# Full attention on one core: scores issued a step ahead, and one ring of three score banks instead of two banks and a separate one

### Which function is being tuned?

```python
# first attention: not causal
scores = jnp.einsum('bhtd,bhsd->bhts', q, k) * scale
attn = jax.nn.softmax(scores.astype(jnp.float32), axis=-1).astype(q.dtype)
y = jnp.einsum('bhts,bhsd->bhtd', attn, v)
# second attention: causal
scores = jnp.einsum('bhqd,bhkd->bhqk', q, k)
causal = jnp.tril(jnp.ones((s, s), dtype=bool))
scores = jnp.where(causal, scores, -jnp.inf)
attn = jax.nn.softmax(scores / jnp.sqrt(jnp.float32(hd)), axis=-1)
ctx = jnp.einsum('bhqk,bhkd->bhqd', attn, v)
```

### What does the change do?

Scores are issued one step ahead of the exponential: in step s TensorE makes the scores of step s+1 (at a group's end those of the next group's first step), and adds the values of step s itself. The two chunk banks and the bank for turned tiles become one ring of three banks, used in a fixed order by chunks, turned outputs and turned maxima. Chunks are spread over the steps by their widths. A step's values are made in two halves of the queries where the step is full, with a chunk between them, and the waits are placed ahead of runs of matmuls. The copy of an output from PSUM moves from VectorE to ScalarE, and turning and dividing the outputs moves a step or more later, past the group's end for the second half. The maxima's DMAs are issued one step earlier, and TensorE waits for them at the head of the last step instead of at the next group's. The back edge of TensorE's loop carries a hint.

```diff
-        p_s = ctx.enter_context(nc.psum_tensor(f"{tag}_ps", [P, 2, 2, CH], F32))
-        p_m = ctx.enter_context(nc.psum_tensor(f"{tag}_pm", [P, 2, CH], F32))
+        p_s = ctx.enter_context(nc.psum_tensor(f"{tag}_ps", [P, PAIRED, 2, CH], F32))
+        p_r = ctx.enter_context(nc.psum_tensor(f"{tag}_pr", [P, 3, CH], F32))
         p_o = ctx.enter_context(nc.psum_tensor(f"{tag}_po", [P, CH], F32))
-        p_t = ctx.enter_context(nc.psum_tensor(f"{tag}_pt", [P, 4, GH, 32], F32))
...
-        per_step = -(-NC // (NS - 3))
+        room = [CH - c0 for _, _, c0 in steps[:NS - 3]]
+        need = [width + 64 for *_, width in chunks]
+        first_chunk, done, k = [0], 0, 0
+        for s in range(NS - 3):
+            while k < NC and (done + need[k] / 2) * sum(room) <= sum(need) * sum(room[:s + 1]):
+                done += need[k]
+                k += 1
+            first_chunk.append(k if s < NS - 4 else NC)
+        first_chunk += [NC] * 3
+
+        ring = []
+        for s in range(NS):
+            ring += [("chunk", k) for k in range(first_chunk[s], first_chunk[s + 1])]
+            if s == 1:
+                ring.append(("out", 0))
+            if s == ends[0] + 1:
+                ring.append(("out", 1))
+            if s == NS - 3:
+                ring.append(("rows", 0))
+        ring += [("none", 0)] * (-len(ring) % 3)
...
+                copy(0, 0)
+                copy(1, 1)
+                with pool.Fori(0, GROUPS // 2 - 1) as i:
                     for par in range(2):
                         g = i * 2 + par
-                        pool.wait_ge(v_ready, 2 + FIRST)
-                        pool.wait_ge(weighted, g * NS + FIRST)
-                        src = vals[:, ds(i // 2 * TPB, TPB), ds((i % 2) * 2 * GH + par * GH, GH), :]
-                        nc.gpsimd.tensor_copy(V[par][:, :, :, 0:HD + 1], src).then_inc(v_ready, 1)
+                        pool.wait_ge(weighted, (g + 1) * NS + 1 + FIRST)
+                        copy(g + 2, par)
...
-                def keep_out(g, half):
-                    u = g * 2 + half
-                    dve.wait_ge(weighted, g * NS + ends[half] + 1 + FIRST)
-                    dve.wait_ge(o_turned, u + FIRST)
-                    nc.vector.tensor_copy(osum[:, :], p_o[:, :]).then_inc(o_kept, 1)
...
                         for s in range(NS):
+                            if s == 2:
+                                normalise(g * 2 - 1, 1, place((g + (GROUPS - 1)) % GROUPS))
                             if s == ends[0] + 2:
-                                keep_out(g, 0)
-                            while k < min(NC, (s + 1) * per_step):
+                                normalise(g * 2, 0, place(g))
+                            for k in range(first_chunk[s], first_chunk[s + 1]):
                                 half_max(k, g + 1)
-                                k += 1
-                            if s == ends[0] + 2:
-                                normalise(g, 0, pos)
                             if s == NS - 3:
                                 finish_maxima(g + 1)
-                        keep_out(g, 1)
-                        normalise(g, 1, pos)
+                normalise(GROUPS * 2 - 1, 1, place(GROUPS - 1))
...
+                def bank_free(use, g):
+                    i = at[use] - 3
+                    while ring[i][0] == "none" or g is None and ring[i][0] == "out":
+                        i -= 3
+                    what, k = ring[i]
+                    before = i < 0
+                    if g is None:
+                        if not before and what == "chunk":
+                            pe.wait_ge(max_read, k + 1 + FIRST)
+                    elif what == "chunk":
+                        pe.wait_ge(max_read, (g if before else g + 1) * NC + k + 1 + FIRST)
+                    elif what == "out":
+                        pe.wait_ge(o_stored, g * 2 + k + 1 + FIRST)
+                    else:
+                        pe.wait_ge(m_split, g + 1 + FIRST)
+
+                def max_chunk(k, par):
                     h, qt, kc, width = chunks[k]
-                    if g is not None:
-                        pe.wait_ge(max_read, g * NC + k - 1 + FIRST)
-                    elif k >= 2:
-                        pe.wait_ge(max_read, k - 1 + FIRST)
+                    bank = at["chunk", k] % 3
                     diag = causal and kc * CH + width == (qt + 1) * P
-                    out = p_m[:, k % 2, 0:width]
-                    mm = nc.tensor.matmul(out, QS[:, par, h, qt * P:(qt + 1) * P],
+                    mm = nc.tensor.matmul(p_r[:, bank, 0:width], QS[:, par, h, qt * P:(qt + 1) * P],
                                           KZ[:, par, h, kc * CH:kc * CH + width], start=True, stop=True)
                     if diag:
-                        mm = nc.tensor.matmul(p_m[:, k % 2, width - P:width], cmaskb[:, 0, :],
+                        mm = nc.tensor.matmul(p_r[:, bank, width - P:width], cmaskb[:, 0, :],
                                               cmaskb[:, 1, :], start=False, stop=True, skip_group_check=True)
...
+                def next_score(s, g, par, pair):
+                    if s < NS - 1:
+                        score(s + 1, g, par, pair)
+                    else:
+                        score(0, g + 1, 1 - par, pair)
+
...
-                def weigh(s, g, par):
+                def weigh(s, g, par, part, parts):
...
+                    width = (CH - c0) // parts
+                    cols = slice(c0 + part * width, c0 + (part + 1) * width)
                     for h in range(GH):
-                        mm = nc.tensor.matmul(p_o[32 * h:32 * h + 32, c0:CH], V[par][:, kt, h, :],
-                                              probs[:, s % 2, h, c0:CH], start=kt == 0, stop=s in ends,
+                        mm = nc.tensor.matmul(p_o[32 * h:32 * h + 32, cols], V[par][:, kt, h, :],
+                                              probs[:, s % 2, h, cols], start=kt == 0 and part == 0, stop=s in ends,
                                               skip_group_check=True)
-                    mm.then_inc(weighted, 1)
-
-                def turn_out(u, maxima_before):
-                    pe.wait_ge(o_kept, u + 1 + FIRST)
-                    pe.wait_ge(m_split, maxima_before + FIRST)
-                    pe.wait_ge(o_stored, u + FIRST)
+                    if part == parts - 1:
+                        mm.then_inc(weighted, 1)
+
+                def turn_out(u, which, g):
+                    pe.wait_ge(o_kept, u + 2 + FIRST)
+                    use = ("out", which)
+                    bank_free(use, g)
+                    dst = turned(use)
                     for t in range(4):
-                        mm = nc.tensor.transpose(p_t[:, t, :, :].rearrange("p h d -> p (h d)"),
+                        mm = nc.tensor.transpose(dst[:, t, :, :].rearrange("p h d -> p (h d)"),
                                                  osum[:, t * P:(t + 1) * P], ident[:, :])
                     mm.then_inc(o_turned, 1)
...
                 pe.wait_ge(operands, 2 * 3 * GH * 16)
                 for k in range(NC):
-                    max_chunk(k, None, 0)
+                    bank_free(("chunk", k), None)
+                    max_chunk(k, 0)
                 pe.wait_ge(m_all, 1 + FIRST)
-                rows0 = p_t[0:GH * TPB, :, :, :].rearrange("p a h d -> p (a h d)")[:, 0:P]
-                nc.tensor.transpose(rows0, mcol[:, :], ident[:, :]).then_inc(m_turned, 1)
-                with pe.Fori(0, GROUPS // 2) as i:
+                bank_free(("rows", 0), None)
+                nc.tensor.transpose(rows_bank(), mcol[:, :], ident[:, :]).then_inc(m_turned, 1)
+                pe.wait_ge(m_stored, 48)
+                for pair in range(PAIRED):
+                    score(0, 0, 0, pair)
+                with nc.Fori(0, GROUPS // 2, engines=bass.OrderedEngineSet([pe.engine]), hint_back_edge=True) as i:
                     for par in range(2):
                         g = i * 2 + par
-                        pe.wait_ge(m_stored, g * 48 + 48)
-                        pe.wait_ge(operands, (g + 2) * (3 * GH * 16))
-                        k = 0
                         for s in range(NS):
-                            score(s, g, par, 0)
-                            first = k
-                            while k < min(NC, (s + 1) * per_step):
-                                if k == first + 2:
-                                    score(s, g, par, 1)
-                                max_chunk(k, g + 1, 1 - par)
-                                k += 1
-                            if k - first <= 2:
-                                score(s, g, par, 1)
+                            hq, kt, c0 = steps[s]
+                            todo = list(range(first_chunk[s], first_chunk[s + 1]))
+                            parts = 2 if c0 == 0 else 1
+                            pe.wait_ge(exped, g * (2 * NS) + (2 * s + 1) + FIRST)
+                            if s == 0:
```

(127 more changed lines are left out.)

11 lines of the change are left out of this document (2 added, 9 removed).

### Where does the old version spend its time?

One profiled execution on the slowest core, in us unless ns is written; L12 is line 12 of the kernel. 1 busy time (PEld: TensorE's weight loads), 2 busy tenths in 40 slices (PEclk: granted clock), 3 DMA queues, 4 the chain that ended last, 5 costly groups with the idle time before them and its releaser, 6 DMA issues. The chain is left out here.

```text
span 7336.3 us, 228324 instructions
## 1 busy us (share of the span) xinstructions
PE 5478.9 (75%) x94991; PEld 3176.4 (43%) x95226; DVE 4621.9 (63%) x9757; ACT 3311.9 (45%) x6753; POOL 2637.1 (36%) x2351
## 2 busy tenths in 40 slices
PE   5777877454777746888888888888888888888874
PEld 1222222112232214555555555555555555555552
DVE  5666666345555545676676666666666766666764
ACT  1444444121333313555555555555555555555542
POOL 0000000000000005555555555555555555655550
PEclk9999999576898967888888888888888888888885
DMA  3011010002111101001100110011001100110000
GB/s 95 14 20 20 13 20 14 26 0 84 27 20 26 20 8 52 23 23 29 32 23 23 29 32 23 23 29 32 23 23 31 34 23 23 31 29 23 23 19 18
DMA packets 99949, 197.56 MB, mean 27 GB/s; under 512 B 23616, under 2 KB 50048, under 8 KB 99328
## 3 DMA queue, kind: packets, MB, share of 16 engines
q1 hardware_dynamic: 94944, 195.44, 10.3%
q10 hardware_dynamic: 4896, 0.84, 0.1%
HBM read 67.45 MB, written 27.26 MB: 13 GB/s over the span
## 5 line engine op out<-in xcount | busy, mean ns | idle before, releaser
L340 DVE TENSOR_REDUCE a_mpart<-a_pm 128x1 f32<-128x512 f32 (+2 forms) x1904 | 1087.4, 628 | 511.9 <-PE a_pm L412 316.7
L517 ACT ACTIVATE a_probs<-a_ps 128x1024 f32<-128x1024 f32 (+3 forms) x896 | 796.0, 930 | 1123.5 <-PE a_ps L433 856.2
L1219 ACT ACTIVATE w_probs<-w_pa,w_nm,w_rqs 128x64 f32<-128x64 f32 x3072 | 971.2, 415 | 126.3 <-DVE w_nm L1367 124.4
L412 PE MATMUL a_pm<-a_KZ,a_QS 128*128 128x512 bf16 (+3 forms) x1869 | 665.1, 390 | 301.9 <-DVE a_mpart L340 187.7
L1212 ACT ACTIVATE w_sq<-w_pr 128x512 f32<-128x512 f32 x768 | 466.2, 607 | 898.4 <-DVE w_sinb L1355 898.4
L324 POOL COPY a_V<-a_vals 128x288 f32 x32 | 14.5, 452 | 1913.0 <-PE a_po L449 1911.7
L1141 PE MATMUL w_pr<-w_xc,w_w 128*128 128x256 f32 (+1 forms) x1152 | 455.6, 576 | 293.9 <-issue 293.9
L433 PE MATMUL a_ps<-a_QS,a_KS 128*128 128x512 bf16 (+3 forms) x1688 | 514.9, 379 | 140.9 <-DMA a_KS<-k_parts 118.1
L929 POOL TENSOR_TENSOR w_sinb<-w_sinb,w_tabk 128x512 f32<-128x512 f32 x384 | 488.4, 1272 | 283.8 <-DVE w_sinb L1355 283.8
L955 POOL TENSOR_TENSOR w_probs<-w_probs,w_rden 128x512 f32<-128x512 f32 x384 | 392.9, 1044 | 539.0 <-DVE w_rden L1377 539.0
L1355 DVE STREAM_SHUFFLE w_sinb<-w_pr 128x512 f32<-128x512 f32 x768 | 562.6, 733 | 0.0
(11 more groups left out here) (218 smaller groups left out, 10160.9 us busy)
## 6 DMA issues: line engine op xcount, KB each, us to landing
w_Vp<-w_V SPq DMA_DIRECT2D x192, 384.0 KB, 3.7
w_Vp<-w_V SPq DMA_DIRECT2D x192, 128.0 KB, 3.4
a_QS<-q_parts SPq DMA_DIRECT2D x136, 96.0 KB, 3.4
a_KZ<-k_parts SPq DMA_DIRECT2D x136, 96.0 KB, 3.6
a_KS<-k_parts SPq DMA_DIRECT2D x136, 96.0 KB, 3.7
q_parts<-a1p_part SPq DMA_DIRECT2D x48, 128.0 KB, 1.8
k_parts<-a1p_part SPq DMA_DIRECT2D x48, 128.0 KB, 1.8
q_parts<-a2p_part SPq DMA_DIRECT2D x48, 128.0 KB, 1.8
```

Of the source, the lines that this page charges most:

```text
L340: nc.vector.reduce_max(mpart[:, h, qt, kc:kc + 1], p_m[:, k % 2, 0:width], AX_X).then_inc(max_read, 1)
L412: mm = nc.tensor.matmul(out, QS[:, par, h, qt * P:(qt + 1) * P], KZ[:, par, h, kc * CH:kc * CH + width], start=True, stop=True)
L517: nc.scalar.activation(probs[:, s % 2, 2 * pair:2 * pair + 2, c0:CH], p_s[:, pair, :, c0:CH], ACT.Exp, scale=SM_SCALE).then_inc(exped, 1)
L1219: op = nc.scalar.activation(probs[:, g, t, c, :], s_of(g)[:, t, c, :], ACT.Exp, bias=nm[:, g, t, c:c + 1], scale=scale_of(g)[:, t, c:c + 1])
```

### What were the times without the change?

| what | value |
|---|---|
| time, median of three runs | 7343.36 us |
| profiled execution: time, span | 7338.15 us, 7336.3 us |
| busy over the span: PE, DVE, ACT | 75%, 63%, 45% |
| first stretch, 180 to 1440 us (first attention's loop and what follows it): PE, DVE, ACT busy | 940.57, 742.02, 534.97 us of 1260 |
| granted TensorE clock there | 0.89 |
| second stretch, 1780 to 2640 us (causal attention): PE, DVE, ACT busy | 622.14, 471.58, 308.60 us of 860 |
| granted TensorE clock there | 0.88 |
| one chunk's matmul alone; two in a run | 0.39 us; 0.59 us |
| two steps' starts in the first attention (first exponential) | 902.66 and 906.78 us |

### What was predicted before the run?

Neither loop was taken as bound by one engine's work: with two banks VectorE and TensorE wait in turn. Savings of 237 us in the first attention and 170 us in the causal one, together 407 us, gave 6940 us, range 6850 to 7040.

### What happened to the run time?

The edit hardly moved the run time (-0.35%).

The kernel after the change takes 7320.23 us (median of six runs, 7316.0 to 7320.73) against 7344.73 us before: ratio 0.9965, 95% interval 0.9952 to 0.9978. It is 24.5 us faster, and 405 us had been forecast.

The account below looks back on a forecast made before the run.

Parts of the forecast that it names:

- A hole of 1.04 us of VectorE in each step of the first attention: Step with five chunks, 4.12 us: VectorE reduces 3.08 us, then waits 1.04 us, which the change should fill.
- A step near 3.15 us: First attention, step with chunks: near the larger of VectorE's 3.08 us and TensorE's 2.96 us, instead of 4.12 us.
- Three steps without chunks and the group's end in 11.2 us: First attention, each group: exponentials of three steps without chunks 6.2 us, some 5 us at the group's end.
- The load itself: Group's end: the operands' load is still waited for, 75.5 us before, 4.7 us a group.
- The four terms of a group: First attention: 13 steps 41 us, three without chunks 6.2, outputs 1.5, group's end some 5; 53.5 us instead of 68.3.
- The causal attention at 40 us a group: Second loop: most of VectorE's 13.6 us idle a group goes, group end stays; 40 us instead of 50.6, saving 170 us.
- The way to the other side: TensorE stalls, clock falls from 0.89 to about 0.65, time about 7500 us; slower by over 0.2% with chance 0.02.

### Why was the prediction wrong?

**The direction was right, the size was not.** 6940 us were forecast, in a range of 6850 to 7040 us; 7320.2 us were measured, 0.35% faster than before instead of 5.5%.

**The main cause: what the steps gained was given back at the ends of the groups, by the place of three DMAs in ScalarE's order.** The change issues the DMAs of the next group's maxima ahead of the exponentials of the last step but one. ScalarE works in order: it waits there for VectorE's last split, issues the three DMAs for 1.81 us, and only then makes exponentials that it could have made some 4 us earlier. TensorE waits 4.3 us for them in the group that was read (77.9 us in all in the first attention, 80.7 us in the causal one, waits that were not there before). The load of the next operands is released by the last scores, so it starts later too, and TensorE waits another 6.2 us for it. With this one line put back, so that the DMAs stand ahead of the last step as before, the kernel took 7157.6 us, 162.6 us less: of 179.5 us that the two loops then gain on the kernel before, 159.6 are lost with the line as changed. That is the largest part of the missing 380 us which a run isolates. The causal attention shows it most plainly: as changed it is 20.0 us slower than before, with the line put back 50.5 us faster (808.6 to 758.1 us from first to last exponential).

The Trainium skill says in "DMA: Bandwidth & Descriptors", section "Issuing engines are not separate DMA queues", that issuing DMAs on several engines saves only the time on the sequencer that issues them, "which is usually small relative to the DMA itself". In this trace it is not small: one issue takes 0.61 us where such a DMA lands 1.9 us after it, and the three in a row hold ScalarE for 1.81 us. Which engine issues matters here for what stands behind it.

**Step by step.** *A hole of 1.04 us of VectorE in each step of the first attention, which a third bank, halved values and an earlier score fill:* right in the main. A full step, one of all 512 queries with five chunks, fell from 4.12 to 3.40 us, and VectorE's hole to about 0.2 us.

*A step near 3.15 us, the larger of 3.08 us of VectorE and 2.96 us of TensorE:* both were too small. With half of the values of each full step left out, so that TensorE had 0.57 us less to do, a full step of the first attention still took 3.40 us: VectorE's 3.08 us and 0.32 us in which it waits for the next step's first chunk. With VectorE's reductions cut to half the width a step took 3.29 us, TensorE's own sum. The values in two halves take 0.57 us each, and a chunk with values behind it takes 0.31 to 0.32 us where one among its kind takes 0.21 us, twice a step, which a sum of lone durations leaves out. With the steps that turn an output, 4.3 to 5.1 us long, the 13 steps of a group take 47 to 48 us instead of 42.5: some 75 us over 16 groups, at 47.2 us with the DMAs put back.

*Three steps without chunks and the group's end in 11.2 us, of which 5 us for the load and the maxima's DMA:* this step failed. It counted the DMA's hiding place on TensorE alone and did not follow ScalarE's order, which one line of the diff changes. The end takes 18.2 us in the trace and took 14.7 us before; with the line put back it is 13.0 us, which is still 29 us too much over 16 groups. The load itself was taken as staying as it was. It did, at 85.5 and 92.3 us of TensorE's waits, where it had been 75.5 and 94.0; with the line put back and the loads of later groups left out as well, the kernel took 7069.0 us, so about 90 us hung on it once ScalarE's stall was gone. (The four terms of a group, 41, 6.2, 1.5 and 5 us, add up to 53.7 us and not to the 53.5 that were used, 3 us in all.)

*The causal attention at 40 us a group, as most of VectorE's idle time goes:* this step failed too. The idle time did not go: over the whole loop VectorE idled 23.1 us a group before and 20.9 us with the DMAs put back. TensorE's work and waits were not summed there. With the DMAs put back it was busy 585.8 us in that stretch, 36.6 us a group with masks and narrow matmuls, and its scores waited 158.4 us, 84.1 of it for the maxima's DMA; a group took 47.4 us. This is a further 118 us.

*The way to the other side, a lower granted clock:* it played a part, not the main one. In the full steps the clock is 1.00, the 2.4 GHz level, and behind the waits of 4.3 and 6.2 us it is half that. Windows of the kernel after (busy us of PE, PEld, DVE, ACT and POOL with instructions, then the granted clock and the DMA share):

```profile
774.00:780.00 6.00, 5.21 (x23) 1.39 (x24) 2.67 (x4) 2.05 (x2) 0.00 (x0) 0.50 0.01 1
743.00:757.00 14.00, 13.77 (x101) 4.31 (x102) 12.77 (x21) 7.75 (x8) 0.00 (x0) 1.00 0.00 0
```

The first line follows the 6.19 us wait for the load. The Trainium skill tells the same in "TensorE: Matmul & The Clock Gate", section "HAM oscillation — how this bites in real kernels": a wait for a DMA lets the clock fall, and the next tile starts cold; the trace agrees. The new stall of 4.3 us adds a second such start to each group: the four scores behind it take 1.95 us at a granted clock of 0.53 (762.9 to 764.8 us), where four at full clock take 1.03 us. Before the change only the load's wait did so: the mean granted clock of the first attention's loop was 0.95 before, 0.92 after, and 0.95 again with the line put back. That cost is inside the 162.6 us.

**What stays open.** The 380 us come out nearly whole. In the first attention 1051.8 us stand against 856 forecast: 89.1 us are the place of the DMAs, some 75 us the steps and some 29 us the rest of the groups' ends. In the causal one 828.6 us stand against 640: 70.5 us and 118 us. But these 118 us are not split further, and the two waits at the group's end stand one behind the other: from the two loops the DMAs' place alone took 160 us, the loads left out alone 154, both together 247. How much the third bank, the earlier scores and the copy on ScalarE each gave was not tried apart; the halved values were, and without them the kernel took 7343.6 us, 23.3 us more than with them.

### What carries over to other kernels?

When work is moved one step earlier on one engine, write down what stands behind it in that engine's order, and which of the others wait for that: three DMAs issued ahead of the last step but one, and not ahead of the last, cost 163 us here. They held ScalarE until their data were ready and for 1.81 us of issues, so such DMAs belong behind the work that others wait for. And when a hole between two engines is filled, sum both engines, with what is left of their waits for each other and the cost of every change between kinds of matmul, before taking the hole as gain: here one stood at 3.40 us and the other at 3.29, where 3.15 had been expected.

### What did the runs show that had not been expected?

- One DMA of 8 KB holds ScalarE for about 0.61 us at its issue (median of 48 in the first attention); three in a row 1.81 us.
- A 512-column bf16 matmul with a run of fp32 values behind it takes the step 0.31 to 0.32 us further, and 0.21 to 0.23 us with another bf16 matmul behind it, also where it stands right after values.
- With 0.57 us of TensorE's work left out of every full step, the full steps of the first attention took 3.40 us as before; with VectorE's reductions cut to half the width instead they took 3.29 us.
